# Expert scores as eight more columns of the values and the residual, in a fused attention and mixture-of-experts kernel

## The diff under test

The values, the residual input and x1 get 8 more columns, so that x1 holds the product of each row with the centred expert weights (each expert's mean over the 128 features taken off). The layer norm's scale is left out of these scores and applied to their differences before the exponentials. To make the columns, the kernel transposes Wv and bv, multiplies them with the centred weights, and multiplies the normalised x with them, times its standard deviation. A ninth extra column of the values is all ones: its weighted sum is the softmax denominator, in place of the sum that ScalarE accumulated. The second transposes and the logits go away. The copies of q move from VectorE to ScalarE, the values are made in six groups of three tiles, three of them within the loop, and the weights of the picks are computed once, after the slots. A first Gelu without effect is put ahead of the experts, and the numbers of filler matmuls change. The core of the diff:

```diff
@@ TensorE
-                pe.wait_ge(projs_loaded, 16)
-                if g >= 2:
-                    pe.wait_ge(v_ready, g - 1)
-                for i in range(GT):
-                    last = pe.matmul(v_bank[g % 2][:, i * D:(i + 1) * D], yT[:, (g * GT + i) * P:(g * GT + i + 1) * P], wv,
+            def turn_weights():
+                pe.wait_ge(consts_ready, CONSTS)
+                pe.wait_ge(projs_loaded, 32)
+                pe.matmul(wg_mean_ps, mean_of[:, :], wg, start=True, stop=True)
+                pe.transpose(wvT_ps, wv[:, 0:D], ident[:, :])
+                pe.wait_ge(bv_loaded, 16)
+                pe.transpose(bvT_ps, bv_all[:, 0:D], ident[:, :]).then_inc(turned_psum, 1)
+
+            def expert_weights():
+                pe.wait_ge(wg_mid_ready, 1)
+                pe.wait_ge(wvT_ready, 1)
+                pe.wait_ge(bvT_ready, 1)
+                pe.matmul(wvg_ps, wvT[:, :], wg_mid[:, :], start=True, stop=True)
+                pe.matmul(bvg_ps, bvT[:, :], wg_mid[:, :], start=True, stop=True).then_inc(wvg_psum, 1)
+
+            def values(i):
+                t0, t1 = i * VT, min((i + 1) * VT, T)
+                pe.wait_ge(y_loaded[(t1 - 1) // GT], 16)
+                pe.wait_ge(wv_ready, 1)
+                if i == 3:
+                    pe.wait_ge(xg_ready, G)
+                elif i:
+                    pe.wait_ge(v_ready, i)
+                for t in range(t0, t1):
+                    last = pe.matmul(v_banks[i][:, (t - t0) * DX:(t - t0 + 1) * DX], yT[:, t * P:(t + 1) * P], wv[:, :],
                                      start=True, stop=True)
                 last.then_inc(v_psum, 1)
...
                 pe.matmul(q_bank[:, :], wq, xnT[:, g % 2, :], start=True, stop=True).then_inc(q_psum, 1)
+                if g:
+                    pe.wait_ge(xg_ready, g)
+                for i in range(GT):
+                    last = pe.matmul(xg_ps[:, i, :], xnT[:, g % 2, i * P:(i + 1) * P], wg_mid[:, :], start=True, stop=True)
+                last.then_inc(xg_psum, 1)
...
-            def turn_x2(b):
-            def logits(b):
...
             keys(0)
             keys(1)
+            turn_weights()
+            expert_weights()
+            values(0)
             turn_x(0)
             keys(2)
+            values(1)
             queries(0)
             turn_x(1)
             keys(3)
+            values(2)
             queries(1)
...
+                if 3 <= s < VG:
+                    values(s)
                 if 0 <= s - PV < B:
                     weigh_values(s - PV)
-                if 0 <= s - LOGITS < B:
-                    logits(s - LOGITS)
-                    if s > B:
-                        keep_warm(4, P)
-                if 0 <= s - TURN_X2 < B:
-                    turn_x2(s - TURN_X2)
-                    if s > B:
-                        keep_warm(6, P)
-            keep_warm(6, P)
+            keep_warm(12, P)
@@ VectorE
+            def mid_weights():
+                dve.wait_ge(turned_psum, 1)
+                dve.tensor_tensor(wg_mid[:, :], wg, wg_mean_ps, ALU.subtract).then_inc(wg_mid_ready, 1)
+                dve.tensor_copy(wvT[:, :], wvT_ps).then_inc(wvT_ready, 1)
+                dve.tensor_copy(bvT[:, :], bvT_ps).then_inc(bvT_ready, 1)
+
+            def expert_columns():
+                dve.wait_ge(wvg_psum, 1)
+                dve.tensor_copy(wv[:, D:DX], wvg_ps).then_inc(wv_ready, 1)
+                dve.tensor_copy(bv_all[:, D:DX], bvg_ps).then_inc(bv_ready, 1)
+
+            def expert_part(g):
+                ts = slice(g * GT, (g + 1) * GT)
+                dve.wait_ge(xg_psum, g + 1)
+                dve.wait_ge(std1_ready, g + 1)
+                dve.tensor_tensor(x_in[:, ts, D:DX], xg_ps, std1[:, ts].unsqueeze(2).broadcast_to([P, GT, E]),
+                                  ALU.mult).then_inc(xg_ready, 1)
...
             def route_top(b):
-                dve.wait_ge(logits_psum, b + 1)
-                for h in range(TB):
-                    last = dve.max(top[:, b * TB + h, :], logits_ps[b % 2][:, h, :])
+                for t in range(b * TB, (b + 1) * TB):
+                    last = dve.max(top[:, t, :], x1[:, t, D:DX])
...
             stats_x(0)
+            mid_weights()
             stats_x(1)
             normalise(0)
             round_turns(0)
+            expert_columns()
             stats_x(2)
...
                 if 0 <= b < B:
-                    dve.wait_ge(probs_ready, TB * (b + 1))
-                    dve.reciprocal(rden[:, b, :], den[:, b, :]).then_inc(rden_ready, 1)
+                    dve.wait_ge(pv_psum, b + 1)
+                    dve.reciprocal(rden[:, b, :], pv_ps[:, :, DX]).then_inc(rden_ready, 1)
                     residual(b)
...
-                if 0 <= r < B:
-                    route_at(r)
-                    route_onehot(r)
+                    route_at(b)
+                    route_onehot(b)
@@ ScalarE's queue of loads
-            act.dma_start(projs_in[:, :], proj_pack).then_inc(projs_loaded, 16)
-            act.dma_start(bv_all[:, :], bv.partition_broadcast(P)).then_inc(bv_loaded, 16)
+            act.dma_start(wv[:, 0:D], proj_pack[:, 0:P]).then_inc(projs_loaded, 16)
+            act.dma_start(projs_in[:, :], proj_pack[:, P:]).then_inc(projs_loaded, 16)
+            act.dma_start(bv_all[:, 0:D], bv.partition_broadcast(P)).then_inc(bv_loaded, 16)
```

More of the change, by code:

```diff
@@ L38, in build @@
     PICKS = N * TOP_K
-    TURN_P, PV, NORM2, TURN_X2, LOGITS, ROUTE = 1, 2, 3, 4, 5, 5
-    STEPS = B + ROUTE + 2
+    DX = D + E
+    DV = DX + 1
+    VT = 3
+    VG = -(-T // VT)
+    TURN_P, PV, NORM2 = 1, 2, 3
+    STEPS = B + NORM2
     QUAD = 4
     QUADS = T * TOP_K // QUAD
-    CONSTS = 10
+    CONSTS = 11
     CHUNKS = 4
@@ L83, in build @@
         neg_half = sb("neg_half", [P, 8])
+        mean_of = sb("mean_of", [P, P])
         zeros = sb("zeros", [P, 1024])
@@ L88, in build @@
         wkT, wr, bias_cols = keys_in[:, 0:P], keys_in[:, P:2 * P], keys_in[:, 2 * P:]
-        projs_in = sb("projs_in", [P, 2 * P + E])
-        wv, wq, wg = projs_in[:, 0:P], projs_in[:, P:2 * P], projs_in[:, 2 * P:]
-        bv_all = sb("bv_all", [P, D])
+        wv = sb("wv", [P, DX])
+        projs_in = sb("projs_in", [P, P + E])
+        wq, wg = projs_in[:, 0:P], projs_in[:, P:]
+        wg_mid = sb("wg_mid", [P, E])
+        wvT = sb("wvT", [P, P])
+        bvT = sb("bvT", [P, P])
+        bv_all = sb("bv_all", [P, DX])
         b2_all = sb("b2_all", [P, E, D])
@@ L95, in build @@
         warm_sin = sb("warm_sin", [P, 2])
-        gated_bv = sb("gated_bv", [P, D])
+        warm_gelu = sb("warm_gelu", [P, 2])
+        gated_bv = sb("gated_bv", [P, DX])
         wkr = sb("wkr", [P, P])
@@ L101, in build @@
         w2 = sb("w2", [P, E, C, D])
-        x_in = sb("x_in", [P, T, D])
+        x_in = sb("x_in", [P, T, DX])
         yT = sb("yT", [P, N])
@@ L106, in build @@
         mv1 = sb("mv1", [P, T, 2])
+        var1 = sb("var1", [P, T])
         rstd1 = sb("rstd1", [P, T])
+        std1 = sb("std1", [P, T])
         xn = sb("xn", [P, 2, GT, D])
@@ L133, in build @@
         top_diff = sb("top_diff", [P, T, 8])
+        top_gap = sb("top_gap", [P, T, 8])
         top_exp = sb("top_exp", [P, T, 8])
@@ L175, in build @@
         weighed_b = sb("weighed_b", [P, ST, ST, D])
-        picked_y = [v, khatT[:, :].rearrange("p (t d) -> p t d", d=D)]
+        picked_y = [rows, khatT[:, :].rearrange("p (t d) -> p t d", d=D)]
         last_hot = [qT[:, :].rearrange("p (t j) -> p t j", j=P), yT[:, :].rearrange("p (t j) -> p t j", j=P)]
-        result = x_in
+        result = x_in[:, :, 0:D]
         y_loaded = [sem(f"y_loaded{g}") for g in range(G)]
@@ L196, in build @@
                                                                       sem("var1_ready"), sem("rstd1_ready"), sem("xn_ready"))
+        turned_psum, wg_mid_ready, wvT_ready, bvT_ready = (sem("turned_psum"), sem("wg_mid_ready"), sem("wvT_ready"),
+                                                           sem("bvT_ready"))
+        wvg_psum, wv_ready, bv_ready = sem("wvg_psum"), sem("wv_ready"), sem("bv_ready")
+        std1_ready, xg_psum, xg_ready = sem("std1_ready"), sem("xg_psum"), sem("xg_ready")
         z_psum, turns_ready, whole_ready, frac_ready, khat_ready = (sem("z_psum"), sem("turns_ready"), sem("whole_ready"),
@@ L236, in build @@
         probsT_bank = [bank[2], bank[3]]
-        pv_bank, x2T_bank, logits_bank = bank[4], bank[5], [bank[6], bank[7]]
+        pv_bank = bank[4]
+        v_banks = [bank[4]] * 3 + [bank[5]] * (VG - 3)
+        turned_bank = bank[0]
+        wvT_ps, bvT_ps, wg_mean_ps = turned_bank[:, 0:P], turned_bank[:, P:2 * P], turned_bank[:, 2 * P:2 * P + E]
+        wvg_ps, bvg_ps = turned_bank[:, 2 * P + E:2 * P + 2 * E], turned_bank[:, 2 * P + 2 * E:2 * P + 3 * E]
+        xg_ps = bank[5][:, 0:GT * E].rearrange("p (t e) -> p t e", e=E)
+        pv_ps = pv_bank[:, 0:TB * DV].rearrange("p (h d) -> p h d", d=DV)
```

(134 more changed lines are left out.)

71 lines of the change are left out of this document (20 added, 51 removed).

## The computation

```python
h = layernorm(x)                                   # no scale, no shift
q, k, v = h @ Wq + bq, ctx @ Wk + bk, ctx @ Wv + bv
khat = cos(k @ Wr + br)
x = x + tanh(g_xattn) * (softmax(q @ khat.T) @ v)  # per batch of 256 rows
f = layernorm(x)
probs = softmax(f @ Wg)                            # 8 experts
w, idx = top_k(probs, 2); w = w / (sum(w) + 1e-9)
moe = sum over the 2 picks of w * (gelu(f @ W1[e] + b1[e]) @ W2[e] + b2[e])
x = x + tanh(g_ffn) * moe
```

## Baseline

| what | value |
|---|---|
| time, median of 3 runs | 116.09 us (115.92 to 117.13) |
| profiled execution, its own time | 116.58 us |
| span of the profiled execution | 114.5 us |
| busy, TensorE / its weight loads | 94.2 us (82%) / 74.8 us (65%) |
| busy, VectorE / ScalarE / GpSimd | 66.9 us (58%) / 55.0 us (48%) / 65.6 us (57%) |
| mean granted TensorE clock | 0.962 |

### Profiler output for the unedited kernel

How to read it: one execution, slowest core, us unless ns; L and a number is a source line. 1 busy time by engine, 2 the same in 40 slices (tenths; PEclk the granted TensorE clock), 3 DMA queues, 4 the chain that set the end, 5 groups by cost and what they waited for, 6 DMA issues and landing times.

```text
span 114.5 us, 2061 instructions
## 1 busy us (share of the span) xinstructions
PE 94.2 (82%) x650; PEld 74.8 (65%) x650; DVE 66.9 (58%) x261; ACT 55.0 (48%) x136; POOL 65.6 (57%) x118
## 2 busy tenths in 40 slices
PE   4599999689999989866748799999999999799000
PEld 1247865358899978652516389988988897698000
DVE  0068999847978879849885112753653230217990
ACT  0465886885999985630000664575367345000000
POOL 7925999960876667841047776877777777000000
PEclk9999999999999999999997699999999999999955
DMA  3999999999300040040001211112111121089952
GB/s 54 249 313 361 353 335 334 330 371 419 127 3 3 10 173 6 0 186 0 6 0 46 57 57 46 46 46 62 59 46 46 46 67 53 23 197 303 339 168 92
DMA packets 13819, 15.54 MB, mean 136 GB/s; under 512 B 1297, under 2 KB 9874, under 8 KB 13810
## 3 DMA queue, kind: packets, MB, share of 16 engines
q1 hardware_dynamic: 12274, 13.00, 35.0%
q0 software_dynamic: 960, 1.97, 5.8%
q10 hardware_dynamic: 576, 0.46, 1.9%
HBM read 10.31 MB, written 5.11 MB: 135 GB/s over the span
## 4 chain that ended last, share of the span: by engine, by line
PE 32%; DVE 19%; POOL 18%; DMA 12%; issue 9%; ACT 5%; SPq 1%; POOLq 1%; DVEq 0%; ACTq 0%
POOL picks L444 9%; PE bank L773 7%; PE bank L754 6%; DMA x_in<-in_x 6%; PE bank L655 4%; DMA khatT<-picks 4%; POOL frac L350 4%; POOL rstd L338 3%; PE bank L644 3%; PE bank L615 3%; DVE khatT L1091 2%; DMA picks<-ys,scatter_at 2%; DVE x_in L1098 2%; PE bank L633 2%; ACT probs L506 2%
## 5 line engine op out<-in xcount | busy, mean ns | idle before, releaser
L429 POOL DMA_INDIRECT xe<-tokens,gather_at x16 | 16.0, 1001 | 10.5 <-DVE gather_at L1002 5.9
L567 ACT ACTIVATE hid<-bank,keys_in 128x256 f32<-128x256 f32 x32 | 13.2, 471 | 14.0 <-PE bank L754 14.0
L444 POOL DMA_INDIRECT picks<-ys,scatter_at x14 | 13.9, 994 | 4.3 <-issue 4.0
L773 PE MATMUL bank<-w,hid 128*128 128x128 f32 x128 | 16.2, 280 | 0.2 <-ACT hid L567 0.2
L773 PEld LDWEIGHTS bank<-w,hid 128*128 128x128 f32 x128 | 14.9, 192 | 1.9 <-issue 1.6
L754 PE MATMUL bank<-xeT,w 128*128 128x256 f32 x64 | 15.2, 380 | 0.6 <-DVE xeT L1053 0.6
L615 PE MATMUL bank<-warm_up,ones 128*128 128x128 f16 (+1 forms) x67 | 13.0, 327 | 1.5 <-POOL warm_up L311 1.5
L754 PEld LDWEIGHTS bank<-xeT,w 128*128 128x128 f32 x64 | 11.5, 190 | 2.2 <-issue 1.0
L557 ACT ACTIVATE weighed_b<-b_all,slot_weight 128x128 f32<-128x128 f32 x16 | 5.5, 396 | 11.5 <-DVE slot_weight L1046 11.5
L1053 DVE COPY xeT<-bank 128x256 f32<-128x256 f32 x8 | 3.4, 425 | 12.7 <-PE bank L744 12.7
L1061 DVE SCALAR_TENSOR_TENSOR ys<-bank,slot_weight,weighed_b 128x128 f32<-128x128 f32 x16 | 4.9, 346 | 9.9 <-PE bank L773 9.9
(11 more groups left out here) (132 smaller groups left out, 197.9 us busy)
## 6 DMA issues: line engine op xcount, KB each, us to landing
w<-in_W SPq DMA_DIRECT2D x4, 512.0 KB, 7.7
w<-in_W SPq DMA_DIRECT2D x8, 256.0 KB, 7.3
picks<-zeros SPq DMA_DIRECT2D x4, 512.0 KB, 6.9
x_in<-in_x SPq DMA_DIRECT2D x4, 256.0 KB, 6.9
tokens<-rows SPq DMA_DIRECT2D x2, 512.0 KB, 2.6
v<-picks SPq DMA_DIRECT2D x4, 256.0 KB, 5.3
khatT<-picks SPq DMA_DIRECT2D x4, 256.0 KB, 5.5
out<-x_in SPq DMA_DIRECT2D x4, 256.0 KB, 2.4
```

What stands on the lines that cost most here:

```text
L429: pool.indirect_dma_start(out=xe[:, j, :], out_offset=None, in_=tokens[:, :], in_offset=bass.IndirectOffsetOnAxis(ap=gather_at[:, j:j + 1] ...
L444: pool.indirect_dma_start(out=picks[:, :], out_offset=bass.IndirectOffsetOnAxis(ap=scatter_at[:, j:j + 1], axis=0), in_=ys[:, e, h, :], in ...
L567: last = act.activation(hid[:, e % 2, c, :], up_bank[e % 2][c // 2][:, c % 2 * CAPACITY:(c % 2 + 1) * CAPACITY], ACT.Gelu_apprx_tanh, bias ...
L773: last = pe.matmul(down_bank[e % 2][:, h * D:(h + 1) * D], hid[:, e % 2, c, h * P:(h + 1) * P], w2[:, e, c, :], start=(h == 0 and c == 0), ...
```

## Timing with the edit

Change in run time: +5.2%.

The changed kernel takes 122.49 us (median of 4 runs, 121.98 to 123.06) where the kernel before took 116.61 us beside it: a ratio of 1.0522, 95% interval 1.0468 to 1.0576, so 5.9 us slower. The profiled execution took 123.06 us, with a span of 121.3 us.

The account below looks back on a forecast made before the run. It took GpSimd's back-to-back gathers and scatters after the slot table as the bound. Its terms, -4.8 - 0.2 + 0.7 + 3.2 = -1.1 us, took 116.09 to 115.0 us, range 112.3 to 118.3.

Parts of the forecast that it names:

- The bound, GpSimd's gathers and scatters behind the slot table: After the slot table: 16 gathers and 14 scatters of about 1.0 us each run back to back, so the end follows the table.
- The late gain of 4.8 us, the one-hot straight behind the residual: After the last residual: 6.55 us to the last one-hot becomes about 1.9 us, counted as -4.8 us.
- The weights of the picks moved behind the table: Before the slot table: the weight sums leave VectorE's queue, counted as -0.2 us.
- The loop, put at +0.7 us: Attention loop: VectorE takes all routing in series, making it about 0.7 us longer although TensorE loses logits of 0.61 us.
- The 2.7 us a batch: Attention loop: VectorE's series time per batch, with the whole routing plus the maximum of 0.69 us.
- The front loss, put at 3.2 us: Before the loop: first transposes of x about 3 us late, four added products, seven value tiles leaving; +3.2 us.
- The products with the expert weights: Front: four small products with the expert weights, each adding about 0.6 us, within the front's 3.2 us.
- The way to slower that it named, bias rows landing late: Front: bias rows, last on their queue, stall VectorE; front loses 6 to 7 us, time 118.5 us; slower by over 1%: 0.30.
- Behind the table, put at nothing: After the slot table: expert weights move there, where TensorE waits for gathers anyway; counted as nothing.

## Afterwards

### Why the prediction was wrong

The prediction was 115.0 us, slightly faster than 116.09; the kernel took 122.49 us, 5.2% more than the kernel before it (interval 4.7 to 5.8%). The main cause is the making of the eight expert columns at the head of the in-order queues of the front stage: with that preparation alone left out the kernel took 117.42 us, 5.1 us of the 5.9 us back. The 5.9 us is a net loss, with a gain of 4.8 us behind the loop already in it.

**The bound, GpSimd's gathers and scatters behind the slot table: right.** The 30 gathers and scatters run back to back (0.3 us of issue between them in both traces) once the slot table is there, and the end follows the table. Between the old and the changed kernel the table moved 5.3 us (57.73 to 63.03) and the time 5.9 us.

**The late gain of 4.8 us, the one-hot straight behind the residual: right.** The step from the last residual to the last one-hot shrank from 6.55 to 1.73 us, by 4.82 us. (The 1.9 us that the prediction gives for an older batch would make 4.65 us; the old trace has 1.73 us, 44.72 to 46.45, which gives its 4.8.) It is real for the end as well: with the preparation left out, the copies of q on VectorE and most products of x with the expert weights dropped, the kernel took 113.28 us (ratio 0.9717).

**The weights of the picks moved behind the table, put at a gain of 0.2 us: nothing found.** From one-hot to table it was 6.46 us and is 6.43 us.

**The loop, put at +0.7 us: too small.** From the first to the last residual the old kernel took 17.36 us and the changed one 19.14 us, +1.8 us. The 2.7 us a batch that the prediction counted for VectorE was right on the mean: seven steps of 2.73 us. The 0.7 us does not follow from it, since seven steps of 2.7 us are 18.9 us, 1.5 us over the old 17.36 us. Most of the growth lies early: the first three steps, in which TensorE also makes a group of values (0.86 us each), took 3.35, 2.93 and 2.75 us, the next three 2.63 to 2.66 us. No run tests whether the values are the reason.

**The front loss, put at 3.2 us: the step that failed.** The prediction made it of first transposes about 3 us late and of four products of 0.6 us, less the values that leave for the loop. The first residual came 8.4 us later (27.36 to 35.73): 5.9 us of it went with the preparation, a further 2.0 us with the copies of q and most products gone as well, and 0.4 us was left. The runs in detail:

- The preparation accounts for 5.9 us (first residual at 29.82 without it). The prediction had the wait, about 3 us at the first transposes of x (4.1 us in the trace), but not that the two engines would wait for each other: VectorE stood 3.05 us for the transposed weights, and TensorE then 0.74 and 2.02 us for VectorE, which had its statistics and normalised rows ahead of the expert columns. Two thirds were a matter of place, the clock of the next point included: with the same work further back in the queues the kernel took 119.07 us, 3.4 us less.
- Within it, the clock. TensorE waited 0.74 and 2.02 us for VectorE, then stood at a granted clock of 0.50, the 1.2 GHz level, from 14.4 to 17.7 us; a value matmul took up to 567 ns there, against a median of 279 ns. Ten filler matmuls in the two waits kept the clock at 1.00 and brought 2.6 us by the medians (119.93 us), 1.7 us by the ratios to the kernel before (1.0522 to 1.0372). The prediction priced every TensorE operation as the old trace showed it, at full clock, for a TensorE that its own change makes wait. The Trainium skill, "TensorE: Matmul & The Clock Gate", section "What's actually happening", has the array at 1.2 GHz after idling and at 2.4 GHz when busy; on these two levels the trace agrees, with 0.50 behind the waits and 0.99 after 17.7 us.
- The copies of q, which the prediction did not price at all. On ScalarE they stand between cosines and exponentials while one bank holds q, and TensorE waited 1.01 us for one of them. With the copies back on VectorE and nothing else changed the kernel took 120.60 us, 1.9 us less by the medians and 1.3 us by the ratios (1.0522 to 1.0411), and the first residual came 3.0 us earlier.
- The products with the expert weights were put at 0.6 us a group; the trace has 0.95 us for a group of eight matmuls. What they cost is not shown. With the preparation left out, moving q to VectorE and dropping most of the products together brought the first residual from 29.82 to 27.79 us, 2.0 us; the copies of q alone had moved it by 3.0 us with the preparation in place, and by 2.2 us with the preparation further back. So these runs leave nothing at the first residual for the products, and no run left out the products alone.

**The way to slower that it named, bias rows landing late: not what happened.** The transpose of the bias rows began 0.25 us behind that of Wv (10.80 after 10.55), and the waits of TensorE behind it were for VectorE's copies, not for a load. VectorE did stall, 3.05 us, but for transposes that stood behind the keys in TensorE's queue.

**Behind the table, put at nothing: 1.5 us, partly open.** From table to end the old trace has 56.77 us and the changed one 58.27 us; the changed one is the slowest of its four runs, and by the medians (5.9 us, with the table 5.3 us later) only 0.6 us is left. About 0.5 us is GpSimd's own queue: from the first to the last indirect DMA 37.78 us before and 38.25 us after, and 38.2 to 38.3 us in five of the six variants of the changed kernel that were run (37.64 us in the one with fillers). The rest is the wait from the last scatter to the first read back, 2.79 us before and 3.72 us after; it ranged from 2.26 to 3.98 us among the six variants, with one trace of each. Where it was short (2.26 or 2.27 us) the rest to the end took 15.7 to 16.1 us, where it was long 15.0 us, so that the two together, 17.9 to 19.0 us, spread less. No run was made for either cause.

With the preparation moved back and the copies of q on VectorE, all work kept, the ratio to the kernel before was 0.9949 (0.9888 to 1.0009), and 1.007 by the medians: the gain behind the loop then pays for the front, and no more.

### What to carry to other kernels

When work moves from the end of a pipeline to its front, price the front by its queues: write down which in-order engine reaches the new wait first, what stands behind it in each queue, and what those operations cost if the idle engine's clock falls. A preparation placed at the head of two queues cost 5.1 us here, with 2.8 us of visible waits on TensorE, and moving the same work behind what was already runnable gave 3.4 us of it back. Price also the helpers that change engine: the four copies of q, moved to free VectorE's queue, cost 1.3 to 1.9 us in ScalarE's.

### What the runs showed that was not expected

Behind two short waits, 0.74 and 2.02 us with 0.6 us of work between them, the granted clock stood at 0.50 for 3.3 us, and filling them with matmuls whose results nobody reads was worth 1.7 to 2.6 us. From the last scatter to the first read back it took 2.26 to 3.98 us in variants whose scatter code is the same, and a short wait there was followed by a longer read.
